# Inverse levels 5 and 6 on 66 weight columns, scaled betas turned on TensorE, and a new order of the head loop

**Profile.** How to read it: one execution, slowest core, us unless ns; L and a number is a source line. 1 busy time by engine, 2 the same in 40 slices (tenths; PEclk the granted TensorE clock), 3 DMA queues, 4 the chain that set the end, 5 groups by cost and what they waited for, 6 DMA issues and landing times.

```text
span 1078.4 us, 19631 instructions; the slowest of 8 cores (1051.5 to 1078.4 us)
## 1 busy us (share of the span) xinstructions
PE 944.1 (88%) x6572; PEld 838.4 (78%) x6572; DVE 684.2 (63%) x1546; ACT 530.9 (49%) x1207; POOL 690.8 (64%) x978
## 2 busy tenths in 40 slices
PE   5578888999999999999989999999999968877995
PEld 2467777888888888888888888878888868756884
DVE  4346474758585857585857585758585836323998
ACT  2674464556565656565645565646565621111331
POOL 3278584677777777777867777677777656312341
PEclk9786998999999999999999999999999989865998
DMA  4202313020212131212121202020202120510210
GB/s 121 60 1 53 34 35 53 23 70 23 70 24 69 26 67 26 67 26 67 26 67 26 67 24 69 23 70 23 70 24 50 26 47 23 167 44 1 59 31 20
DMA packets 128739, 50.45 MB, mean 47 GB/s; under 512 B 69760, under 2 KB 124032, under 8 KB 128640
## 3 DMA queue, kind: packets, MB, share of 16 engines
q1 hardware_dynamic: 128640, 49.20, 19.6%
HBM read 37.06 MB, written 12.12 MB: 46 GB/s over the span
## 4 chain that ended last, share of the span: by engine, by line
PE 54%; DMA 14%; DVE 9%; ACT 8%; POOL 8%; issue 6%; SPq 1%; another core or an unknown queue 0%; POOLq 0%; DVEq 0%; ACTq 0%
PE a L1438 15%; DMA wh<-in_heads 8%; PE ch L1438 8%; PE tiL L1438 7%; PE lvF L1438 7%; PE lvL L1438 6%; PE tiF L1438 5%; DVE pre L983 2%; DMA scr_T<-bT 2%; ACT L727 2%; POOL FF L597 2%; PE a L1524 1%; POOL sinv L518 1%; ACT vd L727 1%; POOL fsp L507 1%
## 5 line engine op out<-in xcount | busy, mean ns | idle before, releaser
L983 DVE SCALAR_TENSOR_TENSOR pre<-a,const,pre 128x1023 f32<-128x1023 f32 (+1 forms) x144 | 158.5, 1101 | 94.7 <-ACT pre L706 93.4
L594 POOL TENSOR_TENSOR NTK<-NTK,PB 128x256 f32<-128x256 f32 x192 | 125.8, 655 | 134.4 <-issue 127.3
L1438 PE MATMUL lvF<-FF,NTK 128*128 128x128 f32 (+3 forms) x896 | 129.3, 290 | 17.3 <-POOL FF L597 16.6
L1438 PEld LDWEIGHTS lvF<-FF,NTK 128*128 128x128 f32 (+3 forms) x896 | 113.9, 188 | 20.9 <-POOL FF L597 20.7
L832 ACT COPY U<-ch 128x128 f32<-128x128 f32 x128 | 33.9, 265 | 191.3 <-PE ch L1438 189.5
L1438 PE MATMUL lvL<-FL,NTK 128*128 128x64 f32 (+3 forms) x896 | 109.2, 266 | 5.5 <-DVE NTK L1028 5.1
L597 POOL TENSOR_TENSOR FF<-FF,PB 128x512 f32<-128x512 f32 x96 | 108.0, 1125 | 0.0
L1438 PEld LDWEIGHTS lvL<-FL,NTK 128*128 128x128 f32 (+3 forms) x896 | 102.9, 185 | 6.0 <-issue 5.2
L594 POOL TENSOR_TENSOR NTK<-NTK,dd 128x256 f32<-128x256 f32 x32 | 27.2, 850 | 93.0 <-PE lvF L1438 93.0
L1438 PE MATMUL a<-xh,whh 128*128 128x512 f32 (+1 forms) x192 | 78.4, 408 | 7.6 <-DVE pre L983 7.6
L1438 PE MATMUL ch<-R,TT 128*128 128x128 f32 x256 | 61.1, 322 | 22.0 <-DVE R L1152 21.8
(11 more groups left out here) (316 smaller groups left out, 2653.7 us busy)
## 6 DMA issues: line engine op xcount, KB each, us to landing
wh<-in_heads SPq DMA_DIRECT2D x16, 512.0 KB, 7.2
scr_A<-NTK SPq DMA_DIRECT2D x32, 256.0 KB, 2.3
TM<-scr_T SPq DMA_DIRECT2D x16, 512.0 KB, 4.1
TT<-scr_TT SPq DMA_DIRECT2D x16, 512.0 KB, 5.5
fsp<-in_experts SPq DMA_DIRECT2D x6, 384.0 KB, 3.8
ow<-in_o_w SPq DMA_DIRECT2D x16, 128.0 KB, 3.8
wh<-in_experts SPq DMA_DIRECT2D x3, 384.0 KB, 3.2
R<-in_xT SPq DMA_DIRECT2D x2, 512.0 KB, 7.9
```

What stands on the lines that cost most here:

```text
L594: nc.gpsimd.tensor_tensor(kl, kl, bcast(pl[:, :, 1:2], [P, C * HALF // n, n]), ALU.mult)
L983: nc.vector.scalar_tensor_tensor(dst, src, w, dst, ALU.mult, ALU.add).then_inc(conv_done if back == HALO else conv_step, 1)
L1438: return nc.tensor.matmul(o, l, r, start=start, stop=stop)
```

**Timings so far.**

| what | value |
|---|---|
| time, median of 3 runs | 1084.35 us (1068.79 to 1129.66) |
| the profiled execution: time, span | 1080.12 us, 1078.4 us |
| TensorE (PE) busy | 944.1 us, 88% |
| PE weight loads (PEld) busy | 838.4 us |
| GpSimd (POOL) busy | 690.8 us, 64% |
| VectorE (DVE) busy | 684.2 us, 63% |
| ScalarE (ACT) busy | 530.9 us, 49% |
| chain that ended last | PE 54%, DMA 14%, DVE 9%, ACT 8%, POOL 8%, issue 6% |
| one pass in the middle | 53.15 us, between the same two `ch` matmuls of the chain, at 412.93 and 466.08 us |

**Computes.**

```python
def step(S, inp):
    q_t, k_t, v_t, g_t, b_t = inp
    S = S * jnp.exp(g_t)[..., None]
    err = v_t - jnp.einsum('bhk,bhkv->bhv', k_t, S)
    S = S + b_t[..., None, None] * (k_t[..., None] * err[..., None, :])
    o_t = jnp.einsum('bhk,bhkv->bhv', q_t, S)
    return (S, o_t)
...
beta = jax.nn.sigmoid(hidden_states @ b_w)
q = _l2norm(q) * Dk ** (-0.5)
k = _l2norm(k)
o = _kda_scan(q, k, v, gk, beta)
```

**Patch.** There are three parts. First, `x_` at level 6 and `t_` at level 5 load 66 weight columns instead of 128 and write 66 rows; `tt_` at level 5, four 128-wide transposes of TM after `add_t` before, becomes four matmuls on 66 weight columns that read XLW, as level 6 did, and no longer wait for `add_t`. For that the level 5 copy of TT is split into two instructions of 32 partitions, and the level 6 copy to SBUF goes to the upper half of a new buffer XU. Second, `nb` is transposed by one TensorE matmul (`turn_nb`), copied by ScalarE (`copy_nbt`) and sent to HBM as rows; before, the DMA wrote it element by element. GpSimd's `columns` gets a new order and finer semaphores. Third, the loops of all engines are written anew: the pass border lies elsewhere, so the inverse and state chain of one head, the convolutions of V and Q, the solve and level 6 fall in other passes, and a part pass is added behind the loop.

```diff
             def send_nb(h):
-                sp.wait_ge(col_done, h + 1)
+                sp.wait_ge(nbt_done, h + 1)
                 wait(sp, nb_in, 16 * h)
-                sp.dma_start(d_nb.rearrange("x t -> t x"), nb[:, h % 2].rearrange("p s b -> p (s b)"),
-                             allow_slow_non_contiguous=True).then_inc(nb_out, 16)
+                sp.dma_start(d_nb, nbt[:]).then_inc(nb_out, 16)
...
-                nc.gpsimd.tensor_scalar(nsum[:], sqs[:, 1:3], EPS_L2, -1.0, ALU.add, ALU.mult)
-                nc.gpsimd.tensor_scalar(qcol[:, n % 3], sqs[:, 0], EPS_L2, 4.0 * DK * EPS_NORM, ALU.add, ALU.mult)
-                nc.gpsimd.tensor_scalar(ssum[:], sqs[:, 1:3], EPS_L2, None, ALU.add).then_inc(sums_read, 1)
-                pool.wait_ge(sums_read, n + 1)
+                nc.gpsimd.tensor_scalar(ssum[:], sqs[:, 1:3], EPS_L2, None, ALU.add).then_inc(ssum_done, 1)
+
+                for s in (L, F):
+                    wait(pool, tt_copied[s], hi(n - 2, LEVELS - 1))
+                wait(pool, nbt_mm, n - 1)
+                if n == 0:
+                    pool.wait_ge(s_bc, 2)
+                pool.wait_ge(ssum_done, n + 1)
                 nc.gpsimd.tensor_tensor(sinv[:], ssum[:], mhalf[:, 0:HALVES * C].rearrange("p (x b) -> p x b", x=HALVES), ALU.pow
                                         ).then_inc(inv_done, 1)
                 pool.wait_ge(inv_done, n + 1)
                 nc.gpsimd.tensor_tensor(sinv2[:], sinv[:], sinv[:], ALU.mult).then_inc(inv2_done, 1)
+                pool.wait_ge(inv2_done, n + 1)
+                nc.gpsimd.tensor_tensor(nb[:, n % 2], sinv2[:], nbeta[:, n], ALU.mult).then_inc(col_done, 1)
+                nc.gpsimd.tensor_scalar(nsum[:], sqs[:, 1:3], EPS_L2, -1.0, ALU.add, ALU.mult).then_inc(ssum_neg, 1)
+                wait(pool, ms_done, n - 2)
+                nc.gpsimd.tensor_scalar(qcol[:, n % 3], sqs[:, 0], EPS_L2, 4.0 * DK * EPS_NORM, ALU.add, ALU.mult).then_inc(sums_read, 1)
 
                 wait(pool, r_init, half(n - 1, F))
-                nc.gpsimd.tensor_tensor(nk[:], nsum[:], sinv[:], ALU.mult)
-
-                for s in (L, F):
-                    wait(pool, tt_copied[s], hi(n - 2, LEVELS - 1))
-                wait(pool, nb_out, 16 * (n - 1))
-                pool.wait_ge(inv2_done, n + 1)
-                if n == 0:
-                    pool.wait_ge(s_bc, 2)
-                nc.gpsimd.tensor_tensor(nb[:, n % 2], sinv2[:], nbeta[:, n], ALU.mult).then_inc(col_done, 1)
+                pool.wait_ge(ssum_neg, n + 1)
+                nc.gpsimd.tensor_tensor(nk[:], nsum[:], sinv[:], ALU.mult).then_inc(nk_done, 1)
 
             def blocks_there(l, h, s):
 
...
             @of_head(0)
+            def copy_nbt(n):
+
+                act.wait_ge(nbt_mm, n + 1)
+                wait(act, nb_out, 16 * n)
+                nc.scalar.copy(nbt[:], A[2][0:HALVES * C, 0:P]).then_inc(nbt_done, 1)
...
             @of_head(1)
             def copy_x(l, h, s):
                 act.wait_ge(x_mm[s], hi(h, l))
-                nc.scalar.copy(XL[:, s], narrow(TI[s])).then_inc(x_done[s], 1)
+                if l < LEVELS - 1:
+                    nc.scalar.copy(XL[:, s], narrow(TI[s])).then_inc(x_done[s], 1)
+                else:
+                    wait(act, tt_mm[s], hi(h - 1, l))
+                    nc.scalar.copy(XU[HALF:, s, 0:C * HALF], TI[s][0:HALF, 0:C * HALF]).then_inc(x_done[s], 1)
 
             @of_head(0)
...
                 if l < LEVELS - 1:
                     n = 1 << l
                     left, _ = pairs(TM[:, s], n)
+                    add = blocked(narrow(TI[s]), n)
                     dve.wait_ge(t_mm[s], mid(h, l))
                     if l > LOW:
+                        dve.wait_ge(tt_mm[s], hi(h, l))
                         dve.wait_ge(t_add[s], mid(h, l - 1))
-                    nc.vector.tensor_tensor(left, left, blocked(narrow(TI[s]), n), ALU.add).then_inc(t_add[s], 1)
+                        left, add = TM[0:HALF, s, :, 0:n], narrow(TI[s])[0:HALF, :, 0:n]
+                    nc.vector.tensor_tensor(left, left, add, ALU.add).then_inc(t_add[s], 1)
 
             @of_head(1)
             def copy_tt(l, h, s):
@@ -1065,9 +1125,16 @@
                 if l > LOW:
                     dve.wait_ge(tt_copied[s], hi(h, l - 1))
                 _, right = pairs(TT[:, h % 2, s], n)
-                if l < LEVELS - 1:
+                if l == LOW:
                     _, new = pairs(quad(TI[s]), n)
                     by_nb(right, new, h, s, n).then_inc(tt_copied[s], 1)
+                elif l < LEVELS - 1:
+                    dve.wait_ge(t_mm[s], mid(h, l))
+                    for m in range(HALF // n):
+                        at = 2 * m * n
+                        ins = nc.vector.tensor_tensor(TT[at:at + n, h % 2, s, :, at + n:at + 2 * n], upper(TI[s])[m * n:(m + 1) * n, :, m * n:(m + 1) * n],
+                                                      bcast(nb[at:at + n, h % 2, s].unsqueeze(2), [n, C, n]), ALU.mult)
+                    ins.then_inc(tt_copied[s], 1)
                 else:
 
...
                 if x == CK:
 
-                    wait(pe, r_init, half(n - 1, F))
+                    wait(pe, nbt_done, n)
                 else:
                     pe.wait_ge(conv_done, cv(n, x) - 1)
...
+
+            @of_head(0)
+            def turn_nb(n):
+
+                pe.wait_ge(col_done, n + 1)
+                pe.wait_ge(r_init, half(n, F))
+                mm(A[2][0:WIDE, 0:P], nbw[:, n % 2], ident[:]).then_inc(nbt_mm, 1)
 
                 else:
 
+                    pe.wait_ge(t_add[s], mid(h, l - 1))
                     pe.wait_ge(tt_copied[s], hi(h, l - 1))
                 left, _ = pairs(TM[:, s], n)
                 for b in range(C):
-                    ins = mm(narrow(TI[s])[:, b], NT[:, s, l - LOW, b], left[:, b])
+                    if l < LEVELS - 1:
+                        ins = mm(narrow(TI[s])[:, b], NT[:, s, l - LOW, b], left[:, b])
+                    else:
+                        at = ((s * HIGH + l - LOW) * C + b) * P + HALF
+                        ins = mm(narrow(TI[s])[0:WIDE, b], NTK[:, at:at + WIDE], left[:, b])
                 ins.then_inc(x_mm[s], 1)
 
             @of_head(1)
@@ -1589,24 +1705,28 @@
                     pe.wait_ge(x_done[s], hi(h, l))
                     if l == LOW:
                         pe.wait_ge(tt_in, 16 * (h + 1))
+                    rows = P if l == LOW else WIDE
                     for b in range(C):
-                        ins = mm(narrow(TI[s])[:, b], TT[:, h % 2, s, b], XL[:, s, b])
+                        ins = mm(narrow(TI[s])[0:rows, b], TT[:, h % 2, s, b, 0:rows], XL[:, s, b])
                     ins.then_inc(t_mm[s], 1)
 
             @of_head(1)
             def tt_(l, h, s):
 
-                if l < LEVELS - 1:
+                if l == LOW:
                     pe.wait_ge(t_add[s], mid(h, l))
                     for b in range(C):
                         ins = nc.tensor.transpose(quad(TI[s])[:, b], TM[:, s, b], ident[:])
                 else:
                     pe.wait_ge(x_done[s], hi(h, l))
-                    _, right = pairs(TT[:, h % 2, s], 1 << l)
+                    pe.wait_ge(tt_copied[s], hi(h, l - 1))
                     if h == 0:
                         pe.wait_ge(s_nt, 2)
+                    _, right = pairs(TT[:, h % 2, s], 1 << l)
+                    x = XU if l == LEVELS - 1 else XLW
+                    to = narrow(TI[s]) if l == LEVELS - 1 else upper(TI[s])
                     for b in range(C):
-                        ins = mm(narrow(TI[s])[0:WIDE, b], XLW[:, s, b * HALF:b * HALF + WIDE], right[:, b])
+                        ins = mm(to[0:WIDE, b], x[:, s, b * HALF:b * HALF + WIDE], right[:, b])
                 ins.then_inc(tt_mm[s], 1)
 
                 n, p, o = h + 1, h - 1, h - 2
+                tt_(6, o, F)
+                y_(o, 2)
+                level(5, p, L)
+                u_(o, 2)
+                level(5, p, F)
+                s_(o, 2)
+                level(6, p, L)
+                proj(h, CV)
+                y_(o, 3)
+                out_(h - 3, 0)
+                u_(o, 3)
+                turn_k(p, L)
+                s_(o, 3)
+                level(0, h, L)
+                y_(o, 4)
+                u_(o, 4)
+...
                 tt_(4, p, L)
+                diag(h)
+                y_(o, 7)
+                x_(5, p, L)
+                level(3, h, L)
+                tt_(5, p, L)
+                t_(5, p, L)
+                level(1, h, F)
+                u_(o, 7)
+                tt_(4, p, F)
+                turn_v(h, L)
+                turn_v(h, F)
+                outputs(o)
                 proj_g(n)
-                t_(4, p, F)
-                x_(5, p, L)
-                level(1, h, F)
-                t_(5, p, L)
-                level(1, h, L)
-                proj(n, CV)
-                tt_(4, p, F)
-                tt_(5, p, L)
+                x_(6, p, L)
+                turn_nb(h)
```

(274 more changed lines are left out.)

168 lines of the change are left out of this document (41 added, 127 removed).

**Predicted.** TensorE was taken to bound the head loop. From 1084 us, 21 us for narrow weights net of added work and 5 us for the new order were subtracted, giving about 1058 us, between 1032 and 1090 in 8 of 10 cases.

**Effect.** The kernel now needs 5.6% less time.

The kernel after takes 1013.24 us and the kernel before 1073.51 us (medians of 10 runs each). The ratio is 0.9443, with a 95% interval of 0.9404 to 0.9483. A second measurement gave 1014.22 against 1078.02 us, ratio 0.9407 (0.9345 to 0.9469). Some runs of either kernel show a lower clock on the cores of one die and take some per cent longer; the ratios leave them out. So the change saves about 60 us, 5.6 to 5.9%. The prediction was 1058 us, 1032 to 1090.

A forecast was written before the change was run, and what follows sets the result against it.

The forecast's parts named there:

- the starting point: Time of the kernel before from which the forecast subtracted its gains: 1084 us.
- element-wise store: Transposed store of `nb` leaves the DMA queue; claimed not to be what the passes wait for, no gain counted.
- the new matmul: Turned betas on TensorE: one matmul added, about 0.2 us a pass.
- The 1.9 us: TensorE's wait for ScalarE's copy of X in two passes, part of the idle time the new order acts on.
- TensorE bounds the head loop: Head loop: TensorE busy 46.77 of 50 us, so work taken out of its stream should come back nearly whole.
- The price of the weights: Level 6 `x_`, level 5 `t_`: four matmuls fall from 0.89 to 0.48 us, 0.41 for each of four groups a pass.
- that of `tt_`: Level 5 `tt_`: from 0.44 us of transposes to about 0.48, twice a pass.
- the 21 us forecast: Narrow weights less the added TensorE work: about 1.35 us a pass, 21 us over 16 heads.
- The size of the order's gain: New loop order recovers part of TensorE's idle time: about 0.3 us a pass, or 5 us.
- The way to the other side: Late inverse and new ScalarE, VectorE copies: TensorE waits 2 us more a pass, about 1095 us; slower by over 2%: 0.14.

**Why the prediction was wrong.**

The direction was right, the size was not: 1058 us was forecast, 1013 us measured, and the stated range did not hold it. About 10 us of the gap lie in the starting point: the sum began at 1084 us, the median of three runs of the kernel before, and ten runs gave 1073.5. The rest is the gain, 26 us by the forecast and 60 measured.

**What caused the gain.** Two things did, of which the first stands alone and the second takes two parts of the change at once.

1. *The transposed betas.* The prediction said that their element-wise store is not what the passes wait for, put its removal at nothing, and counted 0.2 us a pass for the new matmul. With this part alone, and one group of matmuls moved ahead of the projection of K, the old kernel took 1050.58 instead of 1078.02 us: 27.4 us, ratio 0.9732. That is over two fifths of the 63.8 us that the whole change gained beside it (1014.22 us). The 1,024 four-byte elements of a head landed about 12 us after their issue; as rows they take 1 to 2 us. Transfers issued near the store arrived late: in the four long inner passes of the slowest core the weights of a later head took 13 to 19 us instead of 6 to 9. ScalarE casts these weights just ahead of a copy that the inverse levels need, and TensorE waited behind both; on other cores ScalarE waited for the 16-wide blocks. With the betas sent as rows the passes of 54.5 to 63 us all but vanished. The 1.9 us that the prediction read as a wait for ScalarE's copy of X was such a wait for the weights, which are issued 1.1 us ahead of the store in the same queue. The other way round, with the element-wise store put back alone the kernel after took 1151.15 us (on a chip where the kernel before took 1063.27), and ScalarE waited 34.9 us for the blocks over its inner passes, up to 6.6 us at a time, instead of 9.4 us. So the delays go with the store and come back with it; how it delays its neighbours, and why only in some passes of the old order, is not shown. The Trainium skill, DMA: Bandwidth & Descriptors, Rules for kernel authors, says that a strided last dimension becomes one descriptor per element; the packet count of this case agrees, with 16,382 fewer packets for 16 heads.
2. *The new order and the narrow weights together.* With the betas turned, the old order took 1050.58 us with wide weights and 1049.84 with narrow ones. The new order with wide weights took 1050.66 us (on a chip where the kernel before took 1063.27). Both together took 1014.22 us. By passes of the profiled runs, which leave the chips' differences out as far as can be: 53.1, 53.0, 53.0 and 50.8 us. Each alone adds nothing that can be told, both bring about 36 us. The new order here includes GpSimd's new order of the column work, which was not tried alone.

**Two steps failed.** One is the store, put at nothing, that was worth 27.4 us. The other, which came first, is "TensorE bounds the head loop, so whatever is taken out of it comes back nearly whole". At 94% busy that looked safe. But with levels 5 and 6 on narrow weights and the old order otherwise kept the time rose slightly, ratio 1.0061: TensorE's busy time in an undisturbed pass fell from 49.87 to 48.80 us, and the pass only from 53.0 to 52.6. In the kernel before, the chain of waits of a pass gives TensorE 35.6 of 53 us, GpSimd 8.5 and ScalarE 3.7, summed over its pieces. In the kernel after it gives TensorE 43.3 of 49.3 us, and GpSimd none.

**The price of the weights was right**, 0.48 us for four matmuls on 66 columns against 0.84 to 0.90, as was that of `tt_`, 0.48 against 0.44, and of the turned betas, 0.23. The net of 1.25 us a pass, 20 us in all, agrees with the 21 us forecast. What was wrong is where it applies: it counts only in the new order. There the narrow weights bring more than their own 1.56 us a pass, or 25 us: 36 us by the times of the new order with and without them, 47 by the two ratios to the kernel before.

**The clock, which the prediction left out,** hides the gain of the order while the weights are wide, and adds to that of the weights. The new order puts gaps of 1.36, 0.69 and 0.36 us within 5 us of each other in TensorE's work on the states. Between these gaps or just behind them the granted clock falls to 0.50, that is to 1.2 of 2.4 GHz, for 3 to 7 us (once for 10) in 8 of the 13 inner passes of the kernel after, and a pass then takes up to 52.1 instead of 49.3 us with the same waits. With wide weights and the new order it falls in every inner pass of the slowest core, and a pass takes 52.2 to 53.6 us; three passes of another core in which it did not fall took 50.8. So at the full clock the order alone brings 2.3 us a pass, 50.8 against 53.1, and the clock takes nearly all of it back. The narrow weights then bring 29.5 us in the fifteen passes, 23 of them by their own price. The clock can account for the other 6, by estimate: over the 13 inner passes it is 0.96 with them and 0.95 without, and 6.8 us at 0.50 cost a pass 2.8 us. A further 8 us lie ahead of and behind these passes and are not taken apart. The Trainium skill, TensorE: Matmul & The Clock Gate, What's actually happening, tells of a gate that follows how busy the engine has lately been; the rows agree in that the clock falls where TensorE has these gaps, but the same gaps leave it at 1.00 in the pass beside it. Why wide weights make it fall more often stays open.

**The size of the order's gain** was put at 0.3 us a pass, from waits that might go. In an undisturbed pass 53.0 - 49.3 = 3.7 us went, 1.25 by the narrow weights, so 2.4 by the order. Only 0.6 of these are idle time. The rest had been counted as busy: the matmuls of the states, with the time left out in which an earlier matmul still ran, took 10.0 us in a pass of before and 8.1 in one of after, for the same work. A two-record matmul of the states that starts after a wait is 0.49 us long, and one that starts behind others 0.39; in one pass of before 14 of 31 were 0.47 us or longer, in one of after 5 of 30. A busy time holds such restarts, and the prediction took all of it for work.

**The way to the other side**, that VectorE and ScalarE would make TensorE wait 2 us more, did not come: one wait of 1.4 us for ScalarE's copy of U is new, but the waits of a pass together fell. Waits of this kind can cost that much, though. With TensorE's order in the kernel after changed so that `y_`, `u_` and `s_` of four chunks stand together, it took 1169.41 us, with 6.5 us of waits in a pass instead of 2.4.

**What stays open**: which chain holds the old pass at 52.6 to 53 us. With narrow weights in the old order (ratio 1.0061), GpSimd's 3 us of column work were moved behind two of the level updates, ratio 1.0038: TensorE's wait for GpSimd only came one step later. With three convolution steps moved behind the work for the states as well the ratio was 1.0232.

**What to carry to other kernels.**

Before pricing work removed from the busiest engine, see how much of one pass the chain of waits gives to that engine: here it was 35.6 of 53 us, and 1.07 us less of its work brought 0.4 us; in the new order it was 43.3 of 49.3 us, and 1.56 us less brought 2.1. A store that scatters single elements is priced by the queue it blocks and by what is queued behind it, not by its own consumer: 4 KB a head cost 27 us in all here in the old order, and 8 us a pass in the new one. Parts of a change that are each worth nothing can be worth 3% together, so measure them in pairs before dropping one; and look at the granted clock, which can hide what an order saves.

**What the runs showed of the hardware that was not expected.**

- Four matmuls of 64 moving columns take 0.48 us on 66 weight columns and 0.84 to 0.90 on 128, in 32-bit numbers at the full granted clock: here the weight columns set the pace. With 128 moving columns (`lvF`) 66 weight columns bring little: four such matmuls take 0.87 to 0.93 us, and 0.89 to 0.95 on 128.
- A store of 1,024 single elements landed about 12 us after its issue, and in the new order a transfer of 256 KB to HBM, issued 13.6 us behind one, took 8.1 us instead of 2.4.
- In passes in which TensorE was 95% busy, three gaps of 1.4, 0.7 and 0.4 us close together went with a granted clock of 0.50 for 3 us and more in 8 of 13 passes, and the same gaps left it at 1.00 in the other five.
- In four sets of runs the kernel before had medians of 1063 to 1084 us; the kernel after had 1013 and 1014 in two of these sets. That the scattered store makes the time less steady is not shown: in the new order with that store four runs lay between 1149.6 and 1153.1 us.
